# The first half's state read for all heads in two products, zero-padded operand rows, and refitted engine orders

**Profile.** The page is one execution under the profiler, slowest core; times in us unless marked ns, Lnnn a source line. Parts: engine busy times, 40 slices in busy tenths (PEclk is TensorE's granted clock), DMA queues, the critical chain, the costliest instruction groups (busy, mean ns, idle before and its releaser), DMA issues.

```text
span 436.9 us, 8589 instructions
## 1 busy us (share of the span) xinstructions
PE 353.0 (81%) x3278; PEld 277.7 (64%) x3292; DVE 296.4 (68%) x663; ACT 120.3 (28%) x253; POOL 124.6 (29%) x197
## 2 busy tenths in 40 slices
PE   0366864986589699989989998999899978966766
PEld 0245553684467587867868786878687756755644
DVE  4737168716953875798579768957985797756455
ACT  1237434304141323223132413231333122130020
POOL 3733614506722520350044004402420250100000
PEclk9997685657596598989898989989898999999699
DMA  4921513084038823903591394249035703943000
GB/s 127 286 77 34 192 27 83 16 112 45 26 51 121 75 19 110 92 15 62 134 63 50 50 127 44 56 83 107 4 68 128 48 26 30 142 23 50 26 24 24
DMA packets 138344, 31.43 MB, mean 72 GB/s; under 512 B 120496, under 2 KB 136112, under 8 KB 138304
## 3 DMA queue, kind: packets, MB, share of 16 engines
q1 hardware_dynamic: 137808, 30.75, 43.9%
q10 hardware_dynamic: 496, 0.13, 0.1%
HBM read 20.05 MB, written 10.49 MB: 70 GB/s over the span
## 4 chain that ended last, share of the span: by engine, by line
PE 61%; DVE 18%; DMA 6%; issue 6%; POOL 4%; SPq 2%; ACT 2%; POOLq 0%; DVEq 0%; ACTq 0%
PE w L1178 9%; PE bank_o L1313 7%; PE bank_x L1153 6%; PE bank_x L1154 5%; PE bank_x L1155 5%; PE bank_m L1299 4%; PE w L1153 4%; PE w L1154 3%; PE w L1155 3%; PE bank_o L1316 2%; PE w L1167 2%; PE w L1160 2%; DVE fbs L874 2%; DMA x_all<-in_x 2%; PE w L1335 2%
## 5 line engine op out<-in xcount | busy, mean ns | idle before, releaser
L1133 DVE SCALAR_TENSOR_TENSOR work<-bank_x,gate,work 128x256 f32<-128x256 f32 x128 | 61.1, 477 | 38.4 <-PE bank_x L1155 34.4
L1153 PE MATMUL bank_x<-we_hi,h_hi 128*128 128x512 f32 x128 | 59.9, 468 | 3.0 <-DVE work L1133 2.8
L707 POOL TENSOR_TENSOR gpw<-gmv 128x2 f32<-128x2 f32 x8 | 2.0, 248 | 189.4 <-DVE gmv L878 189.4
L1154 PE MATMUL bank_x<-we_lo,h_hi 128*128 128x512 f32 x128 | 54.0, 422 | 0.0
L1155 PE MATMUL bank_x<-we_hi,h_lo 128*128 128x512 f32 x128 | 53.2, 416 | 0.0
L1313 PEld LDWEIGHTS bank_o<-vals,cell 128*128 128x128 f32 x256 | 33.9, 211 | 4.2 <-issue 2.0
L1313 PE MATMUL bank_o<-vals,cell 128*128 128x33 f32 x256 | 34.4, 292 | 1.4 <-DVE cell L1044 1.4
L1153 PEld LDWEIGHTS bank_x<-we_hi,h_hi 128*128 128x128 f32 x128 | 27.1, 212 | 11.7 <-DVE work L1133 5.1
L1155 PEld LDWEIGHTS bank_x<-we_hi,h_lo 128*128 128x128 f32 x128 | 26.4, 207 | 6.5
L1154 PEld LDWEIGHTS bank_x<-we_lo,h_hi 128*128 128x128 f32 x128 | 27.3, 213 | 3.9
L1178 PE MATMUL w<-kv_all,pt_hi 128*32 128x128 f16 x512 | 23.1, 295 | 2.2 <-DVE pt_lo L1065 2.2
(11 more groups left out here) (238 smaller groups left out, 819.5 us busy)
## 6 DMA issues: line engine op xcount, KB each, us to landing
kv_dram<-kv_nat SPq DMA_DIRECT2D x8, 512.0 KB, 3.1
kv_all<-kv_dram SPq DMA_DIRECT2D x64, 64.0 KB, 4.5
vals<-in_ctx SPq DMA_DIRECT2D x16, 128.0 KB, 3.3
we_raw<-in_L_ffn_We SPq DMA_DIRECT2D x2, 1024.0 KB, 6.5
work<-in_x SPq DMA_DIRECT2D x8, 256.0 KB, 2.8
q_dram<-q_nat SPq DMA_DIRECT2D x8, 256.0 KB, 2.2
q_grp<-q_dram SPq DMA_DIRECT2D x8, 256.0 KB, 6.6
o_dram<-work SPq DMA_DIRECT2D x32, 64.0 KB, 4.2
```

The source lines that it names most:

```text
L1133: dve.scalar_tensor_tensor(out=acc[:, j, :], in0=bank_x[k % 2][:, u * D:(u + 1) * D], scalar=gate[:, j, ex:ex + 1], in1=(base if ex == 0 e ...
L1153: pe.matmul(dst, a_hi, b_hi, start=start, stop=False, skip_group_check=True)
L1154: pe.matmul(dst, a_hi, b_lo, start=False, stop=False, skip_group_check=True)
```

**Old kernel.**

| what | value |
|---|---|
| time, median of 2 runs | 438.03 us (436.98 to 439.07) |
| time of the profiled execution | 438.69 us |
| span of the profiled execution | 436.9 us |
| TensorE (PE) busy | 353.0 us, 81% of the span |
| VectorE (DVE) busy | 296.4 us, 68% |
| ScalarE (ACT) / GpSimd (POOL) busy | 120.3 us, 28% / 124.6 us, 29% |
| share of the chain that ended last: PE / DVE / DMA | 61% / 18% / 6% |
| stretch 210 to 250 us: PE / DVE busy | 37.84 us / 31.24 us of 40.00 us |
| the `kv` products of two neighbouring rounds begin at | 205.48 us and 246.42 us |

**Computes.**

```python
# per sequence, layer 1
ig, fg = ifg @ igate_w.T + igate_b, ifg @ fgate_w.T + fgate_b   # ifg = [q, k, v]
cs = cumsum(log_sigmoid(fg))
log_D = where(tril, cs[:, :, None] - cs[:, None, :], -inf) + ig[:, None, :]
D_mat = exp(log_D - max(log_D))
C = (qh @ kh.T) / sqrt(DH) * D_mat
h = C / (maximum(abs(C.sum(-1)), exp(-max_log_D)) + EPS) @ vh
x = x + tanh(g_xattn) * layernorm(h) * ln_scale
# layer 2, on the layernorm of x
h = rmsnorm(x, gamma1)
q, kv = h @ Wq + bq, (h @ Wdown + bdown) @ Wup + bup
out = softmax(q k^T / 4 over the 16 head slots of a token) v
x2 = x + out @ Wo + bo
h2 = rmsnorm(x2, gamma2)
y = x2 + sum_e softmax(h2 @ Wg + bg)[e] * (h2 @ We[e])
x = x + tanh(g_ffn) * y
```

**Modification.**

- The products of queries with the state leave `pv0` and `pv1` (two products of 66 columns each) and become a piece `past` with two products of 132 columns for all heads. It has a turn of `bank_o` of its own, between state and pv0, and ScalarE copies it out in one instruction (`past_out`), where there were two.
- The operands with fewer than 128 rows in `arg0`/`arg1` (27 rows), in the bias products (3 rows) and in the low part of `kv` (64 rows) get zero rows up to 128 (for `a_rows` and `ones3` the added rows hold ones, against zeros on the other side).
- The orders and head lists of all five engines are new; among others, X7 and qk0 now stand between h2T and gate on TensorE.

```diff
-PE_ORDER = [("hT", 3), ("X1", 5), ("arg1", 2), ("down", 3), ("q", 3), ("kv", 3), ("pv0", 2), ("X2", 5), ("X3", 5),
-            ("oT", 4), ("X4", 5), ("qk1", 2), ("wo", 4), ("X5", 5), ("pv1", 2), ("X6", 5), ("arg0", 1), ("X7", 5),
-            ("h2T", 4), ("gate", 4), ("sc_a", 3), ("sc_b", 3), ("X0", 4), ("state", 1), ("pt_a", 3), ("qk0", 1),
-            ("pt_b", 3), ("val_a", 3), ("val_b", 3), ("lgT", 4)]
+PE_ORDER = [("X4", 4), ("pv1", 1), ("X5", 4), ("arg0", 0), ("X6", 4), ("h2T", 3), ("X7", 4), ("qk0", 0), ("gate", 3),
+            ("sc_a", 2), ("sc_b", 2), ("state", 0), ("lgT", 3), ("pt_a", 2), ("X0", 3), ("pt_b", 2), ("val_a", 2),
+            ("val_b", 2), ("hT", 1), ("X1", 3), ("past", 0), ("arg1", 0), ("down", 1), ("q", 1), ("kv", 1),
+            ("pv0", 0), ("X2", 3), ("oT", 2), ("qk1", 0), ("X3", 3), ("wo", 2)]
...
-ACT_ORDER = [("oT_hi", 4), ("pv_out1", 2), ("h2", 4), ("exp0", 1), ("h2_hi", 4), ("lg_t", 4), ("soft_a", 3),
-             ("soft_b", 3), ("pt_hi_a", 3), ("pt_hi_b", 3), ("hT_hi", 2), ("lg_exp", 4), ("dt_hi", 2), ("exp1", 1),
-             ("q_hi", 2), ("kv_hi", 2), ("pv_out0", 1)]
+ACT_ORDER = [("dt_hi", 2), ("past_out", 1), ("q_hi", 2), ("exp1", 1), ("kv_hi", 2), ("oT_hi", 3), ("pv_out0", 1),
+             ("pv_out1", 1), ("h2", 3), ("exp0", 0), ("h2_hi", 3), ("lg_t", 3), ("soft_a", 2), ("pt_hi_a", 2),
+             ("soft_b", 2), ("pt_hi_b", 2), ("hT_hi", 1), ("lg_exp", 3)]
...
-DVE_ORDER = [("dt_lo", 3), ("E0", 5), ("E1", 5), ("q_lo", 3), ("kv_lo", 3), ("E2", 5), ("E3", 5), ("oT_lo", 4),
-             ("E4", 5), ("score1", 2), ("x2", 4), ("E5", 5), ("base", 4), ("E6", 5), ("cell", 2), ("h2_lo", 4),
-             ("x1", 2), ("max_a", 3), ("max_b", 3), ("sum_a", 3), ("E7", 5), ("pt_lo_a", 3), ("norm", 2),
-             ("pt_lo_b", 3), ("sum_b", 3), ("o_a", 3), ("o_b", 3), ("score0", 1), ("hT_lo", 2), ("lg_max", 4),
-             ("gate", 4), ("mask", 1)]
+DVE_ORDER = [("oT_lo", 3), ("score1", 1), ("E3", 4), ("x2", 3), ("E4", 4), ("base", 3), ("E5", 4), ("cell", 1),
+             ("E6", 4), ("h2_lo", 3), ("x1", 1), ("max_a", 2), ("max_b", 2), ("norm", 1), ("E7", 4), ("pt_lo_a", 2),
+             ("sum_a", 2), ("pt_lo_b", 2), ("sum_b", 2), ("o_a", 2), ("o_b", 2), ("mask", 0), ("lg_max", 3),
+             ("score0", 0), ("hT_lo", 1), ("gate", 3), ("E0", 3), ("dt_lo", 1), ("E1", 3), ("q_lo", 1), ("kv_lo", 1),
+             ("E2", 3)]
...
-LAST_LAG = 5
+LAST_LAG = 4
...
         block_mask = sb("block_mask", [P, HH, DH + 1])
-        ones3 = sb("ones3", [3, P], BF16)
+        ones3 = sb("ones3", [P, P], BF16)
         minus_half = sb("minus_half", [P, 4])
...
         wu_hi = sb("wu_hi", [P, 2 * D], F32R)
-        wu_lo = sb("wu_lo", [L, 2 * D], F32R)
+        wu_lo = sb("wu_lo", [P, 2 * D], F32R)
         wg_raw = sb("wg_raw", [P, NC, 32])
...
         wg_lo = sb("wg_lo", [P, NC, 32], F32R)
-        bias3 = sb("bias3", [3, NB], BF16)
+        bias3 = sb("bias3", [P, NB], BF16)
         bd_col = sb("bd_col", [P, 1])
...
         a_part = sb("a_part", [P, 3, S], BF16)
-        m_rows = sb("m_rows", [32, NH, S], BF16)
-        a_rows = sb("a_rows", [32, S], BF16)
+        m_rows = sb("m_rows", [P, NH, S], BF16)
+        a_rows = sb("a_rows", [P, S], BF16)
         wg_b = sb("wg_b", [P, NJ, NH])
...
         mb_ready, d_ready, s_ready, c_ready = sem("mb_ready"), sem("d_ready"), sem("s_ready"), sem("c_ready")
+        past_done, off_evict = sem("past_done"), sem("off_evict")
         pv_done, o_evict, off_scaled, cell_done = sem("pv_done"), sem("o_evict"), sem("off_scaled"), sem("cell_done")
...
                         ins = pool.tensor_tensor(
-                            wu_lo[:, :].rearrange("p (r c a) -> p a r c", a=2, c=H)[:, k],
+                            wu_lo[0:L, :].rearrange("p (r c a) -> p a r c", a=2, c=H)[:, k],
                             wu_raw[0:L, :].rearrange(order, a=2, d=HD)[:, k],
...
+                    pool.wait_ge(off_evict, b + 1)
                     pool.wait_ge(o_evict, 2 * (b + 1))
...
                     wait(act, cell_done, b)
-                    half = bank_o[:, 0:6 * 2 * VW].rearrange("p (k c x) -> p k c x", k=3, c=NC)
+                    half = bank_o[:, 0:4 * 2 * VW].rearrange("p (k c x) -> p k c x", k=2, c=NC)
                     act.activation(hm_v[:, :, :, 2 * p:2 * p + 2, :].rearrange("p j c k e -> p j c (k e)"),
-                                   half[:, 0:2], ACT.Copy)
-                    act.activation(off[:, :, 2 * p:2 * p + 2, :].rearrange("p c k e -> p c (k e)"),
-                                   half[:, 2], ACT.Copy).then_inc(o_evict, 1)
+                                   half, ACT.Copy).then_inc(o_evict, 1)
+                if piece == "past_out":
+                    act.wait_ge(past_done, b + 1)
+                    wait(act, cell_done, b)
+                    act.activation(off[:, :, :, :].rearrange("p c k e -> p (c k e)"), bank_o[:, 0:NC * HH * VW], ACT.Copy)\
+                       .then_inc(off_evict, 1)
                 if piece in ("soft_a", "soft_b"):
                     a = "ab".index(piece[-1])
...
                     dve.memset(lg_t[:, :], 0.0)
+                    dve.memset(wu_lo[L:P, :].bitcast(F32), 0.0)
+                    dve.memset(bias3[:, :], 0.0)
                     dve.memset(wg_raw[:, :, :], 0.0).then_inc(zeroed_dve, 1)
...
                         dve.wait_ge(consts, 2)
-                    wait(dve, pv_done, 2 * b)
+                    wait(dve, past_done, b)
                     dve.tensor_tensor(state[:, :, :, :].rearrange("p c k e -> p c (k e)"),
...
                 if piece == "down":
                     if b == 0:
+                        pe.wait_ge(zeroed_dve, 1)
                         pe.wait_ge(w_lo_ready, 1)
...
                         pe.matmul(bank[:, :], dt[:, tk], wu_hi[:, :], start=True, stop=False, skip_group_check=True)
-                        pe.matmul(bank[:, :], dt[0:L, tk], wu_lo[:, :], start=False, stop=False, skip_group_check=True)
+                        pe.matmul(bank[:, :], dt[:, tk], wu_lo[:, :], start=False, stop=False, skip_group_check=True)
                         bias_mm(bank[:, :], "up").then_inc(kv_done, 1)
                 if piece == "state":
...
                     ins.then_inc(state_done, 1)
+                if piece == "past":
+                    pe.wait_ge(state_ready, b + 1)
+                    fill(bank_o, off_evict, b + 1)
+                    for c in range(NC):
+                        ins = pe.matmul(bank_o[:, c * HH * VW:(c + 1) * HH * VW], qt_all[:, c, b * S + P:(b + 1) * S],
+                                        state[:, c].rearrange("p k e -> p (k e)"), start=True, stop=True)
+                    ins.then_inc(past_done, 1)
                 if piece in ("arg0", "arg1"):
...
                             pe.matmul(bank_pair[i][:, j * NC * P:(j + 1) * NC * P],
-                                      a_rows[0:SLOPE + 3, j * P:(j + 1) * P],
-                                      m_rows_v[0:SLOPE + 3, :, hh, j * P:(j + 1) * P], start=(j == 0), stop=False,
+                                      a_rows[:, j * P:(j + 1) * P],
+                                      m_rows_v[:, :, hh, j * P:(j + 1) * P], start=(j == 0), stop=False,
                                       skip_group_check=True)
...
                     p = int(piece[-1])
                     pe.wait_ge(c_ready, HH * b + 2 * p + 2)
-                    pe.wait_ge(state_ready, b + 1)
                     fill(bank_o, o_evict, 2 * b + p + 1)
...
                         for i in range(2):
-                            pe.matmul(bank_o[:, (2 * n + i) * VW:(2 * n + i + 1) * VW], cell[:, i, n * P:(n + 1) * P],
-                                      vals_v[b % 2][:, j, c, 2 * p + i, :], start=True, stop=True)
-                    for c in range(NC):
-                        ins = pe.matmul(bank_o[:, (8 + 2 * c) * VW:(10 + 2 * c) * VW],
-                                        qt_all[:, c, b * S + P:(b + 1) * S],
-                                        state[:, c, 2 * p:2 * p + 2, :].rearrange("p k e -> p (k e)"),
-                                        start=True, stop=True)
+                            ins = pe.matmul(bank_o[:, (2 * n + i) * VW:(2 * n + i + 1) * VW], cell[:, i, n * P:(n + 1) * P],
+                                            vals_v[b % 2][:, j, c, 2 * p + i, :], start=True, stop=True)
                     ins.then_inc(pv_done, 1)
                 if piece in ("sc_a", "sc_b"):
                     a = "ab".index(piece[-1])
```

More of the change, by code:

```diff
@@ L30 @@
-PE_TAIL = []
-ACT_ORDER = [("oT_hi", 4), ("pv_out1", 2), ("h2", 4), ("exp0", 1), ("h2_hi", 4), ("lg_t", 4), ("soft_a", 3),
-             ("soft_b", 3), ("pt_hi_a", 3), ("pt_hi_b", 3), ("hT_hi", 2), ("lg_exp", 4), ("dt_hi", 2), ("exp1", 1),
-             ("q_hi", 2), ("kv_hi", 2), ("pv_out0", 1)]
[L34 to L39, removed]
@@ L46 @@
[L46 to L49, removed]
-DVE_TAIL = []
[L51 to L55, removed]
```

(36 more changed lines are left out.)

**Estimate beforehand.** The prediction took TensorE to bound the middle rounds, busy 37.84 of 40 us. Its terms made 5.2 us a round, some 31 us over six full rounds, less 5 us for new waits: 412 us, between 400 and 427.

**Effect.** The edit saved 7.4% of the run time.

The kernel after takes 406.36 us (median of 11 runs, 404.10 to 407.43) against 437.53 us for the kernel before (median of 10 runs); the ratio is 0.9265, with a 95% interval of 0.923 to 0.9301. That is 31.2 us less. The prediction was 412 us, between 400 and 427.

The account below looks back on a forecast made before the run.

Parts of the forecast that it names:

- The gaps at changes of rows: In each round, zero rows end weight loads that cannot overlap: 1.0 us in kv, by estimate 0.8 us at q's biases and arg.
- The clock: In X2 and X3 after kv and pv0, clock 0.50 costs about 1.6 us; denser work before it saves half, 0.8 us.
- The wait ahead of the gate: TensorE's wait for the low part of h2, 2.1 us a round, should be covered by X7 and qk0 ahead of the gate.
- The state's products in two: In pv0 and pv1, half as many passes for the state's products save about 0.5 us a round.
- The start: The part before the full rounds; claimed, like the drain, to gain little, with no figure of its own.
- New waits: Over the whole run, 5 us taken off the gain, as VectorE would be busy over 85% of a round.
- The hold-up of pv0: bank_o's added turn and ScalarE copy delay pv0, new orders open 5 us waits a round: 441 us; chance of slower 0.03.

**Why the prediction was right, and where it was not.**

The prediction was 412 us and the kernel after takes 406.36 us (ratio 0.9265, 0.923 to 0.9301). **The main cause is the zero rows.** Put alone into the kernel before, they bring it from 437.99 to 412.22 us; taken alone out of the kernel after, they bring it back to 423.39 us. In the six rounds in the middle they save 16.7 us alone, the orders with the new products of the state save 9.8 us without them, and both together save 24.3 us. The rest of what either shows alone lies in the start, where the two don't add up (see there).

- **The gaps at changes of rows.** The prediction put 1.0 us a round on the six `kv` products and by estimate 0.8 us on the other places. It holds: `kv` went from 2.35 to 1.48 us, and between two kernels that differ in the rows alone a round differs by 1.5 us at clock 1.00 in both. The mechanism was only assumed; it is now seen. With few rows, a weight load sits idle for about 0.25 us and starts only with its own product, 0.43 us after the product before (0.31 us after a bias), where with equal rows the next product follows in 0.23 to 0.32 us. With the same few-row products put side by side by their number of rows, `kv` took 1.87 us in place of 2.36 us.
- **The clock.** The prediction priced the fall behind `kv` and pv0 at 1.6 us a round and counted half of it, 0.8 us. The price was right and the half was not: this term was mis-sized. With few rows and the new orders, two rounds at clock 1.00 took 38.02 and 38.04 us and one with that fall 39.6 us; with the zero rows alone the fall is gone from all four full rounds. Before, the granted clock stood at its lower level, 0.50 (1.2 GHz), in X2 and X3 behind pv0, round by round, and again in the score products and X0; after, it is 1.00 (2.4 GHz) over the rounds from 170 to 290 us. The second fall costs little: with the zero rows alone it stays in three of the four full rounds, which take 37.75 to 37.78 us beside 37.55 us without it. So of the 3.2 to 3.4 us that the zero rows alone take off a full round (from 40.9 us), about 1.5 us is gaps and about 1.6 us the clock. That the gaps bring the fall about is argued, not shown, and few rows alone don't decide it: with the new orders and few rows two rounds ran at 1.00 and others fell. Ahead of the fall behind pv0 TensorE had the `kv` products with their gaps and then pv0; ahead of the one in the score products it had the wait for the gate and the gate's products. The Trainium skill, "TensorE: Matmul & The Clock Gate", part "What's actually happening", says that the clock is gated by how busy the engine has been recently. The runs agree as far as they go: the same products without the gaps kept the 1.00 behind pv0.
- **The wait ahead of the gate.** This was the largest term, 2.1 us a round, "covered" by X7 and qk0. This step failed. The wait went from 16.5 to 10.4 us in 8 times, 0.8 us a round. ScalarE overwrites h2_hi, which X7 of the sequence before still reads, so the rounding of h2 can't begin before X7 is done. Only qk0 covers it: with qk0 moved behind the gate the wait is 16.2 us again, and a round at clock 1.00 takes 37.4 us in place of 36.5 us. The semaphore was in the code (h2_hi waits for the experts of the sequence before).
- **The state's products in two.** Counted at 0.5 us a round, worth nothing in the rounds: with four products in the new turn, six rounds took 216.1 us, with two 217.5 us. In the kernel after, arg1 waits 0.23 us for VectorE behind past, and that slack takes them up. The whole run with four was 411.30 us, but what it lost lies ahead of the rounds, where two scalings on VectorE took 4.88 us beside a GpSimd subtraction in place of 1.24 us.
- **The start.** "Gains little" was wrong. Of the 31.2 us, 9.7 us are gained before the second sequence's `kv`, which begins at 117.07 us in place of 126.72 us. Either part of the change alone already brings most of it: 118.35 us with the zero rows alone, 118.04 us with the new orders and few rows. The largest difference seen is one wait, shown below: TensorE's wait for ScalarE's exponentials, 7.9 us before and 1.0 us after. It isn't the whole cause, as with the zero rows alone 3.7 us of it remain. How far the start's gain belongs to either part stays open.
- **New waits.** Taken as 5 us in all. The drain is 1.8 us longer; over the whole run TensorE waits 9.6 us for a store and its load back (o_dram) in place of 4.1 us, 7.4 us of them in the drain. VectorE, busy 32.8 to 33.8 of 40 us, did not become the limit.

So the total came out near partly by luck: the rounds gave 24.3 us of the 26 us that were forecast, with the clock in the place of the gate's wait, and the start, which was left out, gave the rest. The hold-up of pv0 that stood as the way to a slower kernel did not come: none of TensorE's waits in the kernel after is for the state's copy.

**What to carry to other kernels.**

On TensorE, look at the weight loads in the timeline, not only at the products: an idle time ahead of a load, where the number of rows changes, is time that zero rows give back for a few memsets, or that grouping products by their rows gives back in part. Before counting a wait as covered by the work put in front of it, look for whose operand the awaited piece overwrites: work that reads it covers nothing. When a kernel's gaps sit ahead of stretches with a lower granted clock, count the clock as a gain of its own, price it by what runs in the stretch (here 1.6 us in products of 512 columns and 0.2 us in the small score products), and read it after the change.

**What the runs showed of the hardware that was not expected.**

**In `kv`, weights were loaded ahead only for the same number of rows.** A float32 load of 128 rows behind a product of 128 rows started 0.23 us ahead of its own product; a load of 64 rows behind 128, of 3 behind 64, or of 128 behind 3 started together with its own product, and each such change cost 0.1 to 0.2 us. The Trainium skill, "TensorE: Matmul & The Clock Gate", Part 3, "The mechanism", says that a load overlaps with products in flight only when their row groups differ, though in the same section it also lets one go ahead into a background weight buffer; the traces here show overlap for equal rows, and the measurement decides. The Trainium skill, same page, "Why this matters for your kernels", also says that a product of 32 rows takes as long as one of 128; that agrees as far as 64 rows go: with products of equal rows side by side, the second cost some 0.23 us with 64 rows, and passes of 128 rows follow each other in 0.22 us in the experts.

**Some of VectorE's instructions stand still beside GpSimd.** The long wait at the start before has this behind it. The kernel before, VectorE and GpSimd (timeline, start us, us, what):

```profile
105.45 5.12 DVE L989 SCALAR_TENSOR_TENSOR wo_raw<-work,frs 128x256 f32<-128x256 f32 x2 [0.67 <-DVE work L979]
```

```profile
105.54 4.75 POOL L635 TENSOR_TENSOR we_lo<-we_raw,we_hi 128x2048 fp32r<-128x2048 f32 x1 [0.18 <-POOL frs L669]
```

Then TensorE:

```profile
113.77 1.11 PE L1335 MATMUL w<-ident,work 128*128 128x128 f32 x4 [7.89 <-ACT work L830]
```

The same two VectorE instructions in the kernel after, where GpSimd's order has we_lo later, at 108.62 us:

```profile
100.39 0.88 DVE L999 SCALAR_TENSOR_TENSOR wo_raw<-work,frs 128x256 f32<-128x256 f32 x2 [0.67 <-DVE work L989]
```

```profile
107.86 0.66 PE L1349 MATMUL w<-ident,work 128*128 128x128 f32 x4 [0.99 <-ACT work L838]
```

5.12 us became 0.88 us, and the maximum of the scores, which follows them on VectorE and which the exponentials wait for, begins at 104.08 us in place of 111.67 us, though the score products begin at 102.47 and 102.27 us. The Trainium skill, "GPSIMD Engine Reference", section "Specifications", says that the two engines share interfaces to SBUF and get in each other's way where VectorE has two SBUF inputs, as these have; the two traces agree with it.

Such a stall came back with other instructions, of one tensor input each, and what holds those up isn't shown: with the state read in four products, the two scalings that took 1.24 us took 4.88 us beside the same subtraction, and from the first `kv` to the second it was 37.8 us, where four kernels with the new orders and without such a stall took 32.3 to 33.9 us. VectorE's reductions, by contrast, take 0.67 us beside it, their usual time.
